# Two cross-attention and feed-forward layers: head normalisation, output projection and step order of the attention replaced

**Profiler page.** How to read it: one execution, slowest core, us unless ns; L and a number is a source line. 1 busy time by engine, 2 the same in 40 slices (tenths; PEclk the granted TensorE clock), 3 DMA queues, 4 the chain that set the end, 5 groups by cost and what they waited for, 6 DMA issues and landing times.

```text
span 691.9 us, 10446 instructions
## 1 busy us (share of the span) xinstructions
PE 523.9 (76%) x3872; PEld 355.9 (51%) x3872; DVE 466.3 (67%) x1318; ACT 245.9 (36%) x497; POOL 134.9 (20%) x148
## 2 busy tenths in 40 slices
PE   3125066989898898985654879999999979678895
PEld 3023034656565565754343546766676656345563
DVE  3244346797797878877796535577767762788883
ACT  3013014344443434445462242543554324122221
POOL 1012012433345333201001220220122000012220
PEclk9999567596887977998796765999999985699998
DMA  5458847533625436303001554446554400000000
GB/s 178 136 148 168 243 96 150 113 93 73 144 65 112 108 68 148 85 8 84 17 2 36 125 113 85 117 104 138 122 132 100 88 2 1 0 1 14 15 14 13
DMA packets 43479, 59.85 MB, mean 87 GB/s; under 512 B 18942, under 2 KB 35132, under 8 KB 41616
## 3 DMA queue, kind: packets, MB, share of 16 engines
q1 hardware_dynamic: 43428, 59.19, 36.0%
HBM read 46.05 MB, written 12.95 MB: 85 GB/s over the span
## 4 chain that ended last, share of the span: by engine, by line
PE 47%; DVE 25%; issue 9%; DMA 8%; SPq 7%; ACT 2%; POOL 1%; POOLq 0%; ACTq 0%; DVEq 0%
PE psum L1254 9%; PE psum L1277 8%; PE psum L1267 7%; DVE arena L940 4%; PE psum L1227 3%; PE psum L1218 3%; PE psum L1263 3%; PE psum L1393 3%; PE psum L1303 3%; DMA arena<-one_scr 3%; DVE arena L903 3%; PE psum L1410 2%; SPq L325 2%; DMA fill_scr<-arena 2%; PE psum L1205 2%
## 5 line engine op out<-in xcount | busy, mean ns | idle before, releaser
L657 ACT ACTIVATE arena<-psum 125x448 f32<-125x448 f32 x192 | 102.2, 542 | 146.9 <-PE psum L1267 146.1
L1254 PE MATMUL psum<-arena 99*112 99x375 bf16 (+1 forms) x256 | 95.2, 406 | 47.8 <-DMA arena<-k_scr 29.8
L1267 PEld LDWEIGHTS psum<-arena 102*125 102x125 bf16 x768 | 89.0, 166 | 21.0 <-ACT arena L657 3.7
L903 DVE TENSOR_REDUCE arena<-psum 112x1 f32<-112x375 f32 x128 | 64.2, 541 | 49.6 <-PE psum L1254 49.5
L907 DVE CUSTOM_DVE_ANT_0 arena<-psum,maskqk 112x375 bf16<-112x375 f32 x128 | 66.8, 546 | 40.5 <-issue 40.5
L478 POOL TENSOR_TENSOR arena<-arena 128x224 f32<-128x224 f32 (+1 forms) x32 | 34.8, 1087 | 298.1 <-ACT arena L628 298.1
L1267 PE MATMUL psum<-arena 102*125 102x112 bf16 x768 | 89.1, 249 | 0.9 <-ACT arena L657 0.4
L1277 PE MATMUL psum<-arena 125*32 125x112 f32 x1536 | 87.2, 316 | 0.1
L1254 PEld LDWEIGHTS psum<-arena 99*112 99x112 bf16 (+1 forms) x256 | 33.6, 143 | 89.4 <-issue 47.4
L940 DVE RECIPROCAL arena<-psum 128x224 f32<-128x224 f32 x32 | 49.6, 1549 | 16.9 <-PE psum L1277 16.9
L1227 PE MATMUL psum<-w_v,arena 128*125 128x256 f32 x192 | 56.7, 448 | 2.7 <-ACT arena L621 1.8
(11 more groups left out here) (198 smaller groups left out, 759.6 us busy)
## 6 DMA issues: line engine op xcount, KB each, us to landing
k_scr<-arena SPq DMA_DIRECT2D x48, 187.5 KB, 2.6
arena<-k_scr SPq DMA_DIRECT2D x16, 562.5 KB, 6.3
arena<-k_scr SPq DMA_DIRECT2D x16, 375.0 KB, 7.7
arena<-in_ctx_n SPq DMA_DIRECT2D x10, 375.0 KB
arena<-in_ctx_T SPq DMA_DIRECT2D x10, 375.0 KB, 3.2
arena<-in_ctx_n SPq DMA_DIRECT2D x2, 1500.0 KB
arena<-k_scr SPq DMA_DIRECT2D x16, 187.5 KB, 8.8
q_scr<-arena SPq DMA_DIRECT2D x48, 56.0 KB, 3.8
```

The costliest lines, as they stand in the source:

```text
L657: act.activation(pr[k % 3], t_bank[k % 2][0:KP, 0:GROUP * SQ], ACT.Exp).then_inc(s["p_ready"], 1)
L903: dve.tensor_reduce(nmax[:, k:k + 1], s_bank[k % NS][0:SQ, 0:SK], AX.X, ALU.max, negate=True).then_inc(s["nmax_ready"], 1)
L1254: pe.matmul(dst, qx[b.buf][0:rows, k, :], kx[b.buf][0:rows, k, :], start=True, stop=True).then_inc(s["s_mm"], 1)
L1267: last = pe.matmul(t_bank[k % 2][0:KP, j * SQ:(j + 1) * SQ], kx[t.buf][0:ROWS_T, h, c * KP:(c + 1) * KP], qx[t.buf][0:ROWS_T, h, :], start ...
```

**Starting point.**

| | before |
|---|---|
| median of three executions | 688.48 us (686.47 to 689.86) |
| the profiled execution: its own time, its span | 693.66 us, 691.9 us |
| PE busy | 523.9 us (76%) |
| DVE busy | 466.3 us (67%) |
| ACT busy | 245.9 us (36%) |
| POOL busy | 134.9 us (20%) |
| HBM traffic over the span | 85 GB/s |
| chain that ended last: PE, DVE, DMA | 47%, 25%, 8% |

**Reference program.**

```python
x = x + tanh(g_xattn[0]) * xattn0(layernorm(x), ctx, mask0)          # with w_proj, b_proj
x = x + tanh(g_ffn[0])   * int8_ffn(layernorm(x))                    # fake-quantised
x = x + tanh(g_xattn[1]) * xattn1(layernorm(x), ctx, mask1, maskqk)  # with Wo, bo
x = x + tanh(g_ffn[1])   * fp4_ffn(layernorm(x))                     # 16-element blocks

# one attention
q, k, v = heads(xn @ w_q), heads(c @ w_k), heads(c @ w_v)
p = softmax(masked(q @ k.T * 16 ** -0.5))
return (p @ v).reshape(B, 112, 256) @ w_o + b_o
```

**Change tried.** The weighted values are copied out of PSUM by ScalarE (E), transposed by TensorE so that they lie by query (D), multiplied there by a reciprocal of 112 x 16 sums, transposed back as 256 dense features (G), and projected in two products of 128 features, with the bias as a third product of three bf16 parts. The order of steps is a new list for each layer: T and PV come in pairs, the V products and the N steps stand among the scores, km comes after V2, and W0 and W2 come later. Loads of weights are queued after the first batch's rows, and the int8 quantisation of the first feed-forward's weights (I0 to I2) moves from the start to the last turn and the drain of layer 0. `NP` gives four buffers of exponentials in place of three.

```diff
-NS = 3
+NS, NP = 3, 4
-ORDER = ("N0 N1 N2 N3 qh K1 qm S0 T0 S1 kh T1 S2 T2 PV0 S3 W0 S4 T3 PV1 S5 km T4 PV2 S6 T5 PV3 S7 S8 T6 PV4 "
-         "S9 T7 PV5 S10 S11 T8 PV6 S12 T9 W1 PV7 S13 T10 PV8 S14 T11 W2 PV9 S15 PV10 PV11 V0 V1 V2 X0 A QX X1 Q K0 OUT").split()
+ORDER = (
+    ("qh S0 S1 T0 T1 S2 K1 qm T2 T3 S3 PV0 PV1 S4 V0 kh T4 T5 S5 PV2 PV3 S6 V1 N0 T6 T7 S7 PV4 PV5 S8 V2 N1 km "
+     "T8 T9 S9 PV6 PV7 S10 N2 W0 T10 T11 S11 PV8 PV9 S12 N3 S13 PV10 PV11 S14 E S15 W1 X0 X1 D W2 QX A G Q K0 OUT"),
+    ("qh S0 S1 T0 T1 S2 K1 qm T2 T3 S3 PV0 PV1 S4 V0 kh T4 T5 S5 PV2 PV3 S6 V1 N0 T6 T7 S7 PV4 PV5 S8 V2 km "
+     "T8 T9 S9 PV6 PV7 S10 T10 T11 S11 PV8 PV9 S12 S13 PV10 PV11 S14 E S15 D QX A G Q K0 OUT"),
+)
+LAST_TURN = "S15 I0 D A G OUT NK0 NK1"
+DRAIN = ("T0 T1 TV NV0 T2 T3 PV0 PV1 nkh NV1 T4 T5 I1 PV2 PV3 NV2 T6 T7 PV4 PV5 nkm T8 T9 I2 PV6 PV7 T10 T11 PV8 PV9 "
+         "PV10 PV11 E SD D G OUT WT")
...
 # VectorE
-                            for hf, done in ((0, o_half_ready), (1, s["o_ready"])):
-                                cols = slice(hf * GROUP * SQ // 2, (hf + 1) * GROUP * SQ // 2)
-                                dve.reciprocal(rden[:, cols], pv_bank[:, cols]).then_inc(s["norm_step"], 1)
...
-                                dve.stream_shuffle(rdup[:, cols], rden[:, cols], [HD + j % HD for j in range(32)]).then_inc(s["norm_step"], 1)
...
-                                dve.tensor_tensor(oT.rearrange("p g n -> p (g n)")[:, cols], pv_bank[:, cols], rdup[:, cols], ALU.mult
-                                                  ).then_inc(done, 1)
+                def normalise_heads(n):
+                    dve.wait_ge(s["pvT_mm"], n + 1)
+                    heads = t_bank[0][0:SQ, :].rearrange("q (h d) -> q h d", d=2 * HD)
+                    chain(dve.reciprocal(rden.unsqueeze(2), heads[:, :, HD:HD + 1]))
...
+                    dve.tensor_tensor(o_n, heads[:, :, 0:HD], rden.unsqueeze(2).to_broadcast([SQ, H, HD]), ALU.mult
+                                      ).then_inc(s["o_ready"], 1)
 # ScalarE
+                        elif kind == "E":
+                            act.wait_ge(s["pv_mm"], (n + 1) * STEPS)
+                            act.activation(pvs, pv_bank[:, 0:GROUP * SQ], ACT.Copy).then_inc(s["pv_out"], 1)
+                        elif kind == "G":
+                            act.wait_ge(s["oT_mm"], n + 1)
+                            act.activation(oT, t_bank[1][:, 0:HALF * SQ].rearrange("p (f n) -> p f n", f=HALF), ACT.Copy
+                                           ).then_inc(s["oT_ready"], 1)
 # TensorE
+                def heads_by_query(n):
+                    pe.wait_ge(s["pv_out"], n + 1)
+                    for g in range(GROUP):
+                        last = pe.transpose(t_bank[0][0:SQ, g * 128:(g + 1) * 128], pvs[:, g * SQ:(g + 1) * SQ], ident[:, :])
+                    last.then_inc(s["pvT_mm"], 1)
+                def features_by_row(n):
+                    pe.wait_ge(s["o_ready"], n + 1)
+                    features = o_n.rearrange("q h d -> q (h d)")
+                    for f in range(HALF):
+                        last = pe.transpose(t_bank[1][:, f * SQ:(f + 1) * SQ], features[:, f * 128:(f + 1) * 128], ident[0:SQ, 0:SQ])
+                    last.then_inc(s["oT_mm"], 1)
-                            for g in range(GROUP):
-                                if g == GROUP // 2:
-                                    pe.wait_ge(s["o_ready"], t.n + 2)
-                                last = pe.matmul(s_bank[OUT_BANK][0:SQ, 0:D], oT[:, g, :], w_o[l][:, g, :], start=g == 0, stop=g == GROUP - 1)
+                def projection(n):
...
+                    dst = prep[OUT_BANK][0:SQ, 0:D]
+                    pe.matmul(dst, ob_ones[:, :], ob[:, l, :], start=True, stop=False)
+                    for f in range(HALF):
+                        last = pe.matmul(dst, oT[:, f, :], w_o[l][:, f, :], start=False, stop=f == HALF - 1)
 # SyncE: what stood ahead of the first batch's rows
-                    for n in range(3):
-                        sp.dma_start(wT1[n][:, :], a[f"ffn0_{n}"]).then_inc(ffn_w_loaded[0], 16)
                     sp.wait_ge(one_stored, 32)
                     sp.wait_ge(prologue_done, 1)
                     constant_rows(l, 0)
...
-                if l == 0:
-                    for t, n in ((w_q[1], "w_q1"), (w_k[1], "w_k1"), (w_v[1], "w_v1"), (w_o[1], "w_o1")):
-                        sp.dma_start(t[:, :, :], a[n]).then_inc(w1_loaded, 16)
-                    for n in range(3):
-                        sp.dma_start(w4[n][:, :], a[f"ffn1_{n}"]).then_inc(ffn_w_loaded[1], 16)
+            store_queries(s, 0)
+            store_keys(s, 0)
+            place_queries(s, 0)
+            place_fill(s, 0)
+            place_keys(s, 0)
+            for n in range(3):
+                sp.dma_start(w4[n][:, :], a[f"ffn1_{n}"]).then_inc(ffn_w_loaded[1], 16)
+            for t, n in ((w_q[1], "w_q1"), (w_k[1], "w_k1"), (w_v[1], "w_v1")):
+                sp.dma_start(t[:, :, :], a[n]).then_inc(w1_loaded, 16)
...
+            for n in range(3):
+                sp.dma_start(wT1[n][:, :], a[f"ffn0_{n}"]).then_inc(ffn_w_loaded[0], 16)
```

More of the change, by code:

```diff
@@ L94, in blocks, with item, turn_items @@
         return tile.rearrange("p (r n) -> p r n", n=BLK)
[L97 to L113, removed]
+def item(name, turn):
+    kind = name.rstrip("0123456789")
+    return kind, int(name[len(kind):] or 0), turn + LAG.get(name, LAG.get(kind))
+def turn_items(l, turn):
+    if l == 0 and turn == NB:
+        names = DRAIN
+    elif turn == NB:
+        names = DRAIN
+    elif l == 0 and turn == NB - 1:
+        head = ORDER[l].split()
+        names = " ".join(head[:head.index("S15")]) + " " + LAST_TURN
+    else:
+        names = ORDER[l]
+    for name in names.split():
+        kind, k, n = item(name, turn)
+        if kind == "W" and not 1 <= turn < NB - 1:
+            continue
+        if kind in ("T", "PV", "E", "D", "G", "OUT", "S", "A", "K", "V", "kh", "km", "qh", "qm", "N", "X", "QX", "Q") and not 0 <= n < NB:
+            continue
+        if l and kind in ("I", "NK", "NV", "nkh", "nkm", "WT"):
+            continue
+        yield kind, k, n
 def tiles_pipeline(iteration):
@@ L161, in build_program @@
         w_v = [sb(f"w_v{l}", [128, HALF, D]) for l in range(2)]
-        w_o = [sb(f"w_o{l}", [128, GROUP, D]) for l in range(2)]
+        w_o = [sb(f"w_o{l}", [128, HALF, D]) for l in range(2)]
+        ob_row = sb("ob_row", [1, 2, D])
+        ob_rest = sb("ob_rest", [1, 2, D])
+        ob_parts = sb("ob_parts", [1, 3, 2, D], BF16)
+        ob = sb("ob", [3, 2, D], BF16)
+        ob_ones = sb("ob_ones", [3, SQ], BF16)
         b_q = [sb(f"b_q{l}", [128, HALF]) for l in range(2)]
@@ L221, in build_program @@
                 FFN = at[0]
[L222 to L225, removed]
+        pr = [take(KP, [GROUP * SQ]) for _ in range(NP)]
+        pvs = take(128, [GROUP * SQ])
+        rden = take(SQ, [H])
+        o_n = take(SQ, [H, HD])
+        oT = take(128, [HALF, SQ])
         nmax = take(SQ, [H])
@@ L237, in build_program @@
         vecs = take(128, [4, HALF])
-        bv_col = take(128, [HALF, 32])
+        bv_col = take(128, [HALF])
         m_one = take(H, [SK], BF16)
@@ L324, in _ @@
                              a["ctx_n"][rows].rearrange("b p n -> p b n")).then_inc(ctx_loaded[half], 16)
-            sp.dma_start(w_o[0][:, :, :], a["w_o0"]).then_inc(w_o0_loaded, 16)
+            for l in range(2):
+                sp.dma_start(ob_row[:, l, :], a[f"w_o{l}"][HD:HD + 1, 0, :]).then_inc(w_o0_loaded, 16)
+            sp.dma_start(w_o[0][:, :, :], a["w_attn0"][:, :, 3 * D:4 * D]).then_inc(w_o0_loaded, 16)
             sp.wait_ge(one_row, 2)
@@ new lines, in store_queries, with place_queries @@
+            def store_queries(s, n):
+                for part, split in enumerate(("qh_ready", "qm_ready", "ql_ready")):
+                    sp.wait_ge(s[split], n + 1)
+                    sp.dma_start(q_scr[n % NBUF, part].rearrange("(f p) n -> p f n", f=HALF),
+                                 qparts[:, part]).then_inc(s["q_stored"], 16)
+            def place_queries(s, n):
+                i = n % NBUF
+                sp.wait_ge(s["q_stored"], (n + 1) * 48)
+                for g, run in RUNS:
+                    sp.dma_start(qx[i][HD * g:HD * (g + run)],
+                                 q_scr[i, 0:run].rearrange("p (d h) n -> (p d) h n", d=HD)
+                                 ).then_inc(s["rows_loaded"][i], 16)
@@ L362, in constant_rows, with turn_transfers @@
                     [ROWS_T - ROWS_QK, H, SQ])).then_inc(const_rows[l], 16)
[L364 removed]
+            def turn_transfers(l, turn):
                 s = attn[l]
[L367 to L391, removed]
[L392 to L451 removed]
@@ L453, in _ @@
-            for n in range(NB, NB + 2):
-                sp.wait_ge(attn[1]["ctx_loaded"][n % NBUF], (n // NBUF + 1) * 32)
+                if turn + 3 < NB:
+                    if l == 0:
```

(229 more changed lines are left out.)

542 lines of the change are left out of this document (211 added, 331 removed).

**Forecast.** Two limits in turn were taken to bound the kernel: VectorE at layer 0's seam between turns, TensorE in layer 1. 688 less 36, less 6, plus 5, plus 3 gave 654 us, range 630 to 682.

**After the run.** Slower: a run takes 3.4% more time than it did.

The changed kernel takes 710.34 us (706.97 to 714.43) against 687.48 us of the kernel before on the same chip: a ratio of 1.034, 95% interval 1.026 to 1.042. It is slower by 3.4%, where 654 us were forecast. Ratios leave out executions over 1.5% longer than their kernel's fastest; medians do not. The profiled execution took 708.94 us with a span of 707.2 us, 15.3 us more than the one shown of before.

The account below looks back on a forecast made before the run.

Parts of the forecast that it names:

- Layer 1 is bound by TensorE at full clock; its turns stay near 22.5 us, 3 us worse in all: Layer 1's turns: TensorE at full clock sets the pace, near 22.5 us each; the new seam adds 3 us.
- The way to the other side: Both layers: middle key part some 8 us later, TensorE waits for rows, clock falls; about 705 us; slower had 0.09.
- Layer 0's turns, 36 us less by six turns at about 23 us: Layer 0's turns lose VectorE's stall at the seam and most slow clock: 29.0 to about 23 us, 36 us less.
- The start, 6 us less: Start: first scores some 15 us earlier, but the second batch's rows wait behind weights; 6 us less counted.
- The three int8 quantisations, 5 us more: Drain of layer 0: three weight quantisations move to VectorE there, adding 5 us.

**Why the forecast was wrong.**

The main cause of the slowdown is that the change makes the next batch's keys later in each turn of layer 1: the score rows, which go by way of HBM, then arrive after TensorE wants them, and the clock falls behind each wait. In layer 1 the low key part, the last of three, was stored 15.3 us after the first score of a turn instead of 6.1, and its rows landed 12.6 us after that, so a turn took 28 us instead of 22.4; six turns lost 35.3 us. With the steps of layer 1 that make the next batch's keys (and, between them, the middle query part) put back early in the turn, and nothing else, the changed kernel took 668.74 instead of 710.34 us, and its turn 22.2 us. The kernel before, with nothing but the middle key part of layer 1 made some 7 us later, took 756.45 instead of 688.12 us.

Point by point, from the profiled executions:

- **"Layer 1 is bound by TensorE at full clock; its turns stay near 22.5 us, 3 us worse in all."** This step failed. TensorE bounded layer 1 only as long as the rows came 4.0 us early, and the new order made the store of the low part 9 us later. Layer 1's turns and drain together cost 28.0 us, not 3. The work itself is as forecast: with the keys early a turn takes 22.2 us.
- **The way to the other side** named this mechanism, with late rows at each turn and the lower clock, but got only the 0.09 that slower had. Its own numbers decide it once the old place of the store is known: 6.1 us into the turn, 8 us later and 11 us of transfers make 25.1 us, longer than the 22.5 us of the turn, so late rows were to be expected and not a side chance. Measured were 9.2 and 12.6 us, 27.9 us in all. Its time of 705 us is near the measured one by a wrong sum: it left layer 0 at 29 us a turn, and layer 0 gained.
- **Layer 0's turns, 36 us less by six turns at about 23 us.** The mechanism held in part: TensorE's wait for VectorE's row maxima at the seam fell from 8.2 to 4.2 us in five turns, its busy time from 130.0 to 105.4 us, and the granted clock rose from 0.80 to 0.89. The size was off: five turns gave 19.9 us, at 24.4 us each, and the sixth belongs to the loss at the end. Late rows had a part here as well: ahead of three first scores TensorE waited 1.1 to 1.7 us, and the last of these comes 24.7 us after the first score before it, 12.0 to the store of the low part and 12.6 behind it. With the keys early in both layers and the quantisations in the first turn five turns took 116.4 us, 23.3 each.
- **The start, 6 us less.** The first scores came 18.7 us earlier, near the 15 forecast, and TensorE then waited 10.2 us for the second batch's rows, as forecast. The end of batch 0 came 13.1 us earlier: the direction was right, the 6 us too few.
- **The three int8 quantisations, 5 us more.** They were mis-sized. The last turn and the drain of layer 0 grew by 22.6 us. Moved to other turns they gave 9.0 us back there and the three turns took 13.3 us more (711.38 us); moved to the first turn they gave 9.2 us back and cost 5.5 us before (706.63 us). With the keys early as well the end lost another 8.7 us. So the end of layer 0 was about 9 us of quantisation ahead of the heads, about 9 us of the last batch's late rows, and 4.8 us that stay open.
- **What is left is faster.** With the quantisations in the first turn and the keys early in both layers, the rebuilt attention took 646.88 us against 684.83 of the kernel before on the same chip: 38 us less, where 34 were forecast. Dense projection, normalisation by query and paired steps were not what made it slower.

**What to carry to other kernels.**

When a reordering moves a step whose result goes through memory to the next turn, add its new place in the turn to the measured time from there to the landing: if the sum is longer than the turn, that sum is the least that the new turn takes, whatever the engines save. Here the room was 4.0 us and the shift 9 us. Work that is moved to another place is not free there until it is measured: the three quantisations took 18.7 us of VectorE at the end of layer 0, 28.3 in its turns and 17.5 at the first seam, and cost time in each.

**What the runs showed of the hardware.**

- A wait can cost several times itself through the clock. In the kernel before with the middle key part late, TensorE waited 2.5 us ahead of one turn, and the granted clock then stood at 0.50 from 511 to 531 us although TensorE was busy 4.00 of every 4 us; what kept it there no run shows. The turn grew by 14 us.
- The same list of steps in layer 1 ran at two paces: 22.2 us a turn at a granted 1.00 with the keys early in layer 1 alone, 23.9 us at 0.93 with the keys early in both layers and the quantisations in the first turn. TensorE's waits at the seam were the same, 1.2 and 0.4 us at most; what decides between the two no run shows.
- The row maxima, 3.5 KB a transfer, took 2.1 us from issue to landing in layer 1 before and 7.3 us in the changed kernel, where they were issued right behind the 1.1 MB of key rows.
- A VectorE subtraction of 112 x 16 elements took 0.175 us, or up to 1.81 us in layer 0 of the kernel before, while POOL was quantising weights (POOL from 220.94 for 1.79 us, VectorE beside it from 220.96 for 1.80 us). In the changed kernel POOL is not at work there, and all 16 take 0.174 to 0.176 us. The split of the maxima took 4.7 us in that turn (1.05, 0.17, 1.80, 0.17 and 1.49 us) and takes 0.9 us in the changed kernel, which the forecast had not counted. The Trainium skill says in "SBUF — State Buffer", "Who interferes with whom", that a VectorE instruction with two SBUF inputs and a GpSimd instruction that reads SBUF shut each other out; the trace agrees, with 1.81 against 0.175 us.
